# Unit maxima and divisions inside the first expert layer, combine's gathers into later experts' weight space, last tile reordered

**Profiler page.** The page is one execution under the profiler, slowest core; times in us unless marked ns, Lnnn a source line. Parts: engine busy times, 40 slices in busy tenths (PEclk is TensorE's granted clock), DMA queues, the critical chain, the costliest instruction groups (busy, mean ns, idle before and its releaser), DMA issues.

```text
span 548.0 us, 7825 instructions
## 1 busy us (share of the span) xinstructions
PE 440.1 (80%) x1911; PEld 287.4 (52%) x1919; DVE 455.3 (83%) x780; ACT 243.6 (44%) x470; POOL 210.6 (38%) x245
## 2 busy tenths in 40 slices
PE   0886617999999999922577899995789999999984
PEld 0664403566655665511464666672455655656553
DVE  3999886889999999986678699667889979989963
ACT  4211423455444445436644345563358856523221
POOL 4434003887566666457318555158100100000000
PEclk9979756999999999965559899997899999999998
DMA  7991101221111111137692223220000000000000
GB/s 259 444 426 71 38 0 31 87 86 39 48 48 38 38 38 38 38 101 232 216 395 106 86 85 108 81 71 17 1 0 0 1 2 0 10 19 10 10 11 19
DMA packets 20758, 45.88 MB, mean 84 GB/s; under 512 B 3138, under 2 KB 14275, under 8 KB 20227
## 3 DMA queue, kind: packets, MB, share of 16 engines
q1 hardware_dynamic: 15458, 32.80, 16.1%
q0 software_dynamic: 4128, 11.80, 7.6%
q10 hardware_dynamic: 1152, 1.05, 0.6%
HBM read 37.39 MB, written 8.26 MB: 83 GB/s over the span
## 4 chain that ended last, share of the span: by engine, by line
PE 53%; DVE 27%; issue 7%; POOL 4%; ACT 4%; DMA 3%; DVEq 1%; SPq 0%; POOLq 0%; ACTq 0%
PE psA L642 16%; PE psB L642 14%; PE psY L642 12%; PE psH L590 6%; DVE spare L1304 3%; DVE later L1264 2%; DVE big L1470 2%; PE psX L590 2%; POOL big L551 2%; DVE both_b L1497 1%; DMA v_cb<-side_in 1%; POOL slots L501 1%; DVE later L1295 1%; DVE qs L1451 1%; DVE spare L1295 1%
## 5 line engine op out<-in xcount | busy, mean ns | idle before, releaser
L642 PE MATMUL psA<-big,xgT 128*128 (+3 forms) x213 | 84.1, 510 | 1.2 <-ACT xgT L954 1.0
L642 PE MATMUL psB<-big,xgT 128*128 (+3 forms) x220 | 81.0, 479 | 0.0
L642 PE MATMUL psY<-big,hT_b 128*128 (+3 forms) x280 | 67.2, 380 | 1.5 <-ACT hT_b L967 0.8
L642 PEld LDWEIGHTS psB<-big,xgT 128*128 128x128 f32 (+1 forms) x220 | 36.5, 166 | 35.8 <-issue 25.2
L642 PEld LDWEIGHTS psY<-big,hT_b 128*128 128x128 f32 (+1 forms) x280 | 50.3, 190 | 7.9 <-issue 1.5
L954 ACT ACTIVATE xgT<-psX 128x256 f32<-128x256 f32 (+1 forms) x55 | 20.9, 379 | 72.0 <-PE psX L590 72.0
L642 PEld LDWEIGHTS psA<-big,xgT 128*128 128x128 f32 (+1 forms) x220 | 34.8, 173 | 25.7 <-issue 17.1
L1278 DVE RECIPROCAL acc<-acc 128x256 f32<-128x256 f32 x24 | 41.8, 1742 | 1.3 <-POOL acc L435 1.1
L573 POOL TENSOR_TENSOR v_cb<-ek,ratio (+1 forms) x16 | 10.7, 686 | 79.3 <-ACT ek L1218 78.4
L435 POOL TENSOR_TENSOR acc<-acc,ratio 128x256 f32<-128x256 f32 x24 | 24.2, 1007 | 41.2 <-DVE acc L1272 41.1
L455 POOL DMA_INDIRECT xg<-c_rows,token_of x23 | 24.6, 1070 | 38.8 <-DVE token_of L1386 27.6
(11 more groups left out here) (276 smaller groups left out, 1031.0 us busy)
## 6 DMA issues: line engine op xcount, KB each, us to landing
big<-w_in SPq DMA_DIRECT2D x3, 4096.0 KB, 27.1
big<-w_in SPq DMA_DIRECT2D x6, 704.0 KB, 10.4
spare<-w3q_in POOLq DMA_DIRECT2D x12, 256.0 KB, 3.0
ys<-y_b SPq DMA_DIRECT2D x23, 128.0 KB, 2.5
big<-w_in SPq DMA_DIRECT2D x3, 768.0 KB, 11.5
big<-w_in SPq DMA_DIRECT2D x6, 352.0 KB, 3.7
big<-w_in SPq DMA_DIRECT2D x3, 384.0 KB, 5.6
x_tok<-x_in SPq DMA_DIRECT2D x1, 1024.0 KB, 9.5
```

Of the source, the lines that this page charges most:

```text
L642: mm = pe.matmul(ps, a, b, start=(i == 0), stop=(i == len(terms) - 1))
```

**Timings so far.**

- median of three runs: 549.08 us (548.29 to 549.75)
- profiled execution: its time: 549.8 us
- profiled execution: its span: 548.0 us
- busy in the span: TensorE, VectorE, ScalarE, GpSimd: 440.1, 455.3, 243.6, 210.6 us
- TensorE in 240 to 270 us: 8.16 of 30 us
- VectorE in 240 to 270 us: 20.08 of 30 us

**Computes.**

```python
x = x + _L0_ffn_ref(_L0_cond_ref(x, side, side, ...), ...)   # 8 experts, top 2
x = x + _L1_ffn_ref(_L1_cond_ref(x, side, side, ...), ...)   # 8 experts, top 1, and a shared one
x = x + _L2_ffn_ref(_L2_cond_ref(x, side, side, ...), ...)   # quantised, scale per row
x = x + _L3_ffn_ref(_L3_cond_ref(x, side, side, ...), ...)   # quantised, scale per block of 32

# in _L0_ffn_ref
h = jax.nn.silu(jnp.einsum('th,efh->etf', x, w1)) * jnp.einsum('th,efh->etf', x, w3)
y = jnp.einsum('etf,ehf->eth', h, w2)
coef = (jax.nn.one_hot(sel, 8) * mult[..., None]).sum(axis=1)
out = jnp.einsum('te,eth->th', coef, y)

# in _L2_ffn_ref, for each weight matrix
Wr = W[:, idx]
w_scale = jnp.max(jnp.abs(Wr), axis=1, keepdims=True) / 448.0
qw = _fp8(Wr / w_scale)
y = qx * scale_x @ (qw * w_scale).T * scale
```

**Modification.** The maxima of the five units and one computation of all scales move into VectorE's work of the first expert layer, and the divisions and absolute values into ScalarE's, with the divided values written in place and a buffer of absolute values for each unit. The gathered result rows go into the weight space of the second layer's experts from the third on, whose loads then wait for combine's end; the gathers start once the first layer's results are stored. The five results are made three ahead of combine and two inside it. GpSimd's last scatter and first split move behind the third and fourth unit's results. In the last tile the absolute values no longer wait for the previous tile's down product, and transposes and products of the halves are interleaved.

```diff
         wt_m = spare[:, 2048:2048 + WU // 2].bitcast(BF16)
-        w2_m = [wt_m, acc[:, 0, :].bitcast(BF16)]
+        w2_m = [spare[:, i:i + CH].bitcast(BF16) for i in (0, CH, 3 * TIME + 2, 6 * TIME + 2, 7 * TIME + 2)]
         wr, wr_m = spare[:, 1024:1024 + F2], spare[:, 1728:1728 + F2 // 2].bitcast(BF16)
...
-        back_a, back_b = v_cb[:, :, :], ek
+        back_a, back_b = (w1_1[:, k, 3:E + 1, :].rearrange("p e f -> p (e f)")[:, 0:TILES * CH]
+                          .rearrange("p (t c) -> p t c", t=TILES) for k in range(KT))
         back1 = w1_1[:, 0, 1:E + 1, :].rearrange("p e f -> p (e f)")[:, 0:TILES * CH]\
...
         wq_rounded = sem("layer3_units_rounded")
+        w2_largest = sem("layer2_units_largest_known")
         w2_scaled, w2_rounded = sem("layer2_units_scaled"), sem("layer2_units_rounded")
...
                 sp.wait_ge(gathered[t], 32)
+                if e0 >= 3:
+                    sp.wait_ge(gather_used, TILES)
                 for src, dst in ((w1_1_in, w1_1), (w3_1_in, w3_1), (w2_1_in, w2_1)):
...
             pool.wait_ge(euk_exp, EUK0 + (LAYERS - 1) * KT)
+            def gather_back(t):
+                for rows, slot in ((back_a, slot_a), (back_b, slot_b)):
+                    pool.indirect_dma_start(
+                        out=rows[:, t, :], out_offset=None, in_=ys0,
+                        in_offset=bass.IndirectOffsetOnAxis(ap=slot[:, t:t + 1].bitcast(U32), axis=0))\
+                        .then_inc(gathered[t], 16)
             for j in range(2 * GROUPS, LAYERS * GROUPS):
...
                     gather_x0(t)
+                if j == LAYERS * GROUPS - 1:
+                    pool.wait_ge(S0.y_out, 16 * T0)
+                    gather_back(0)
                 add_own_terms(j, j % GROUPS)
-            pool.wait_ge(S0.y_out, 16 * T0)
-            pool.wait_ge(grp_made, LAYERS * GROUPS)
-            pool.wait_ge(own_ready, LAYERS * GROUPS)
-            for t in range(TILES):
-                for rows, slot in ((back_a, slot_a), (back_b, slot_b)):
-                    pool.indirect_dma_start(
-                        out=rows[:, t, :], out_offset=None, in_=ys0,
-                        in_offset=bass.IndirectOffsetOnAxis(ap=slot[:, t:t + 1].bitcast(U32), axis=0))\
-                        .then_inc(gathered[t], 16)
+            for t in range(1, TILES):
+                gather_back(t)
...
             load_unit3(3, 1)
-            for t in range(TILES // 2, TILES):
+            for t in range(TILES // 2, TILES - 1):
                 scatter1(t)
+            unit3_result(2, 0)
+            load_unit3(4, 0)
+            scatter1(TILES - 1)
...
             pool.wait_ge(wq_kept, U2)
+            unit3_result(3, 1)
+            load_unit3(5, 1)
             split_unit2(0)
             assert U2 == U3 // 2 - 1
-            with pool.Fori(2, U3 // 2) as pair:
-                steps.enter(pair - 2, 1)
+            with pool.Fori(3, U3 // 2) as pair:
+                steps.enter(pair - 3, 1)
                 for i in range(2):
...
                     load_unit3(2 * pair + i, i)
-                split_unit2(pair - 1)
-            steps.leave(U3 // 2 - 2)
+                split_unit2(pair - 2)
+            steps.leave(U3 // 2 - 3)
+            split_unit2(U2 - 1)
             unit3_result(U3 - 2, 0)
...
-            for i in range(2):
-                js = range(i * J3 // 2, (i + 1) * J3 // 2)
+            def last_turn(i):
                 pe.wait_ge(S23.h_sb, 2 * TILES + i)
-                pe.wait_ge(S23.hT_sb, 2 * TILES - 1 + i)
-                for j in js:
+                pe.wait_ge(S23.hT_sb, 2 * TILES - 1)
+                for j in range(i * J3 // 2, (i + 1) * J3 // 2):
                     mm = turn(psH[:, j * P:(j + 1) * P], h_q[:, j * P:(j + 1) * P])
                 mm.then_inc(S23.hT_ps, 1)
-                pe.wait_ge(S23.hT_sb, 2 * TILES + i)
-                pe.wait_ge(S23.y_sb, 2 * TILES - 1)
+            def last_down(js):
                 for j in js:
                     mm = pe.matmul(psY[:, :], hT_w[:, j, :], L3[3](j, P)[0], start=(j == 0), stop=(j == J3 - 1))
+                return mm
+            last_turn(0)
+            pe.wait_ge(S23.hT_sb, 2 * TILES)
+            pe.wait_ge(S23.y_sb, 2 * TILES - 1)
+            last_down(range(0, J3 // 4))
+            last_turn(1)
+            last_down(range(J3 // 4, J3 // 2))
+            pe.wait_ge(S23.hT_sb, 2 * TILES + 1)
+            mm = last_down(range(J3 // 2, J3))
             mm.then_inc(S23.y_ps, 1)
...
+            FIRST2 = GROUPS + 7
+            ROWS2 = [slice(r * CH, (r + 1) * CH) for r in range(2)]
+            def divide_unit2(u):
+                act.wait_ge(w2_scaled, 1)
+                for r, c in enumerate(ROWS2):
+                    q = 2 * u + r
+                    act.activation(w2_m[u][:, c], raw2[:, q, :], ACT.Abs, scale=qs[:, 0, q:q + 1])
+                    done = act.activation(raw2[:, q, :], raw2[:, q, :], ACT.Copy, scale=qs[:, 2, q:q + 1])
+                done.then_inc(wq_abs, 1)
             def kept(t, layer):
...
                 lo, hi = (layer - 1) * GROUPS + 2, layer * GROUPS + 2
-                with act.Fori(lo, min(hi, T0 - 1)) as t:
+                if layer == 1:
+                    with act.Fori(lo, hi) as t:
+                        step0(t, kept(t, layer))
+                    continue
+                for t in range(lo, min(hi, T0 - 1)):
                     step0(t, kept(t, layer))
+                    if FIRST2 <= t < FIRST2 + U2:
+                        divide_unit2(t - FIRST2)
             step0(T0 - 1, kept(T0 - 1, LAYERS - 1), last=True)
...
-            ROWS2 = [slice(r * CH, (r + 1) * CH) for r in range(2)]
-            def divide_unit2(u):
-                act.wait_ge(w2_scaled, u + 1)
-                for r, c in enumerate(ROWS2):
-                    q = 16 * (u % 2) + r
-                    act.activation(wt[u % 2][:, c], raw2[:, 2 * u + r, :], ACT.Copy, scale=qs[:, 2, q:q + 1])
-                    done = act.activation(w2_m[u % 2][:, c], raw2[:, 2 * u + r, :], ACT.Abs, scale=qs[:, 0, q:q + 1])
-                done.then_inc(wq_abs, 1)
             def result_unit2(u):
...
                 for r, c in enumerate(ROWS2):
-                    q = 16 * (u % 2) + r
-                    done = act.activation(wq[:, c], wt[u % 2][:, c], ACT.Copy, scale=qs[:, 1, q:q + 1])
+                    q = 2 * u + r
+                    done = act.activation(wq[:, c], raw2[:, q, :], ACT.Copy, scale=qs[:, 1, q:q + 1])
                 done.then_inc(wq_made, 1)
-            divide_unit2(0)
-            divide_unit2(1)
-            for u in range(U2 - 1):
+            for u in range(3):
                 result_unit2(u)
-                if u + 2 < U2:
-                    divide_unit2(u + 2)
                 keep_unit2(u)
...
                     keep_cT(1, t - 2)
-                if t == 0:
-                    result_unit2(U2 - 1)
-                    keep_unit2(U2 - 1)
+                if 3 + t < U2:
+                    result_unit2(3 + t)
+                    keep_unit2(3 + t)
                 if t == TILES // 2:
...
             keep_hT(S23, 2 * TILES - 2, hT_w, F3)
-            act.wait_ge(S23.y_ps, 2 * TILES - 1)
             halves = [slice(i * F3 // 2, (i + 1) * F3 // 2) for i in range(2)]
...
                 act.activation(h_m[:, c], q_b[:, c], ACT.Abs, scale=ROUND).then_inc(h_abs, 1)
+            act.wait_ge(S23.y_ps, 2 * TILES - 1)
             for i, c in enumerate(halves):
...
             group_and_h0(GROUPS, 0, first=True)
+            def largest2(u):
+                dve.wait_ge(ld_raw2, 16 * 2 * U2)
+                dve.tensor_reduce(out=qs[:, 0, 2 * u:2 * u + 2], in_=raw2[:, 2 * u:2 * u + 2, :], axis=AX.X, op=ALU.max,
+                                  apply_absolute_value=True).then_inc(w2_largest, 1)
+            def scales2():
+                q = slice(0, 2 * U2)
+                dve.wait_ge(w2_largest, U2)
+                link(ts(qs[:, 1, q], qs[:, 0, q], 1.0 / FP8_MAX, None, ALU.mult))
+                link(dve.reciprocal(qs[:, 2, q], qs[:, 1, q]))
+                ts(qs[:, 0, q], qs[:, 2, q], ROUND, None, ALU.mult).then_inc(w2_scaled, 1)
             for layer, g0, g1 in ((1, 1, GROUPS), (2, 0, GROUPS), (3, 0, GROUPS - 1)):
+                if layer == 2:
+                    for g in range(g0, g1):
+                        group_and_h0(layer * GROUPS + g, g)
+                        if g < U2:
+                            largest2(g)
+                        elif g == U2:
+                            scales2()
+                    continue
                 with dve.Fori(g0, g1) as g:
...
-            def scale_unit2(u):
-                if u >= 2:
-                    dve.wait_ge(wq_made, u - 1)
-                q = slice(16 * (u % 2), 16 * (u % 2) + 2)
-                link(dve.tensor_reduce(out=qs[:, 0, q], in_=raw2[:, 2 * u:2 * u + 2, :], axis=AX.X, op=ALU.max,
-                                       apply_absolute_value=True))
```

(18 more changed lines are left out.)

**Outcome.** Change in run time: -2.9%.

The changed kernel took 533.33 us (median of four runs, 531.91 to 533.48) against 548.79 us before (median of four, 548.29 to 549.75): a ratio of 0.971 with a 95% interval of 0.9689 to 0.9732, 15.5 us less. The profiled execution of the changed kernel was the fastest of the four, 531.91 us, with a span of 530.3 us.

What follows compares the result with a forecast made beforehand. The prediction took combine to be held up by ScalarE's five serial units, with further waits in the second expert layer and last tile; 2 - 9 - 3.5 - 3 = -13.5 gave 535.6, taken as 535.5 us, range 530.5 to 542.

Steps and rivals of the forecast that it cites:

- The maxima cost about 2 us in the first expert layer, the divisions nothing: In the first expert layer's loop, five maxima with scales cost VectorE about 2 us; ScalarE's divisions cost nothing.
- The feared slow way: Strongest slower case: five first-layer steps stretched some 11.5 us, late expert loads cancel combine's gain; near 552 us, slower 0.03.
- Combine ends near 266 instead of 275 us, 9 us won: Between the expert layers, ScalarE no longer works through five units before the sigmoids; combine ends near 266, 9 us won.
- the gathers land near 263 us: Between the layers, two gathers come early, fourteen follow the last group's additions at about 243 and last 18 us.
- The expert weights may wait for combine: Second expert layer's weight loads wait for combine, but are needed only at its fifth tile, more than 30 us later.
- The third unit's result comes 3.5 us earlier: In the second expert layer, GpSimd's last scatter and split come behind the third unit, removing TensorE's wait: 3.5 us won.
- The last tile gives 3 us: In the last tile, the first half is ready 1.8 us earlier and transposes overlap products: 3 us won.

**Why the prediction was right.**

The main cause of the 15.5 us, and its largest part, is that the five weight units' maxima, divisions and absolute values left the way from the first expert layer to the second: with that part put back alone the changed kernel took 540.58 us instead of 533.33, and with that part alone the kernel before fell from 548.97 to 542.52 us. By the same test, each part put back alone, the last tile's new order gives some 4 us, GpSimd's new order some 2 us, and the early gathers nothing that could be measured in the whole (533.51 us). These add up to 13.6 of the 15.5 us; the rest is not assigned, and the medians are not good to much better than a microsecond each. The forecast was 535.5 us in a range of 530.5 to 542; measured were 533.33, from 548.79. Its steps in turn:

- *The maxima cost about 2 us in the first expert layer, the divisions nothing.* About 1 us too dear: the layer was 1.2 us longer in the changed kernel's profile, and 0.95 us in the kernel with the units alone. VectorE's timeline in the changed kernel (start, duration, engine, line, operation) shows how; line 1523 is the product of gate and up, 1607 a maximum, 1614 the first of the scales. Before, the products of gate and up followed one another every 6.36 us; with the maxima:

```profile
139.94 0.66 DVE L1523 TENSOR_TENSOR both_b<-both_b,psB 128x512 f32<-128x512 f32 x1
...
144.06 0.66 DVE L1607 TENSOR_REDUCE qs<-r 128x2 f32<-128x512 f32 x1
...
146.80 0.66 DVE L1523 TENSOR_TENSOR both_b<-both_b,psB 128x512 f32<-128x512 f32 x1
...
153.17 0.66 DVE L1523 TENSOR_TENSOR both_b<-both_b,psB 128x512 f32<-128x512 f32 x1
...
172.30 0.66 DVE L1523 TENSOR_TENSOR both_b<-both_b,psB 128x512 f32<-128x512 f32 x1
176.43 0.63 DVE L1614 TENSOR_SCALAR qs<-qs 128x10 f32<-128x10 f32 x1
...
179.24 0.66 DVE L1523 TENSOR_TENSOR both_b<-both_b,psB 128x512 f32<-128x512 f32 x1
```

  The first step with a maximum takes 6.86 us, the next four 6.37 to 6.38, and the step with the three scale operations 6.94. So the first maximum cost 0.5 us and the four others together less than 0.1. In part they went into VectorE's idle time, as three steps with a maximum (first row, changed kernel) show beside three steps of the kernel before (second row; length, then busy time and instructions of TensorE, its weight loads, VectorE, ScalarE and GpSimd, granted clock, DMA share, GB/s):

```profile
153.17:172.30 19.13, 18.78 (x74) 11.44 (x73) 18.92 (x26) 8.61 (x18) 12.44 (x13) 1.00 0.13 41
147.70:166.78 19.08, 18.87 (x74) 11.51 (x73) 17.90 (x23) 8.55 (x18) 12.11 (x13) 1.00 0.16 41
```

  VectorE's idle time falls from 1.18 to 0.21 us in three steps, and the steps are 0.05 us longer in all. Its busy time rises by 1.02 us only, though three maxima last 0.66 us each, so its other instructions took less time beside them. Why the first maximum did not go in as the others did, no run shows. The divisions cost nothing that shows: the two steps after 179.24 take 6.27 us each, with ScalarE busy 19.49 of 30 us. The feared slow way, five steps each stretched by a reduction and its divisions and late expert loads on top, did not come; its terms as named (11.5 us more in the layer, 9 us of combine lost again, 3.5 and 3 us won) add up to about 554 us from 549.1, and not to the 552 that was written.

- *Combine ends near 266 instead of 275 us, 9 us won.* Right in size: the way from the recurrence's last reciprocal to the end of the second layer's routing fell from 45.72 to 36.85 us, by 8.87, with the last addition of combine starting at 265.28 us. It was right to put this on ScalarE's serial work. The forecast let the gathers land near 263 us and combine end just behind them; that share was wrong, and in so far the 266 us were luck. With the gathers early and the units late, this way was as long as before (45.72 us); with the gathers late and the units early it was 1.14 us longer than in the changed kernel, and the whole took 533.51 us. In the changed kernel no addition of combine waits for a gather. What bounded combine before was its first sigmoid, which stood behind the five units' divisions and four of their results; it started at 253.22 us after the change, and before it at

```profile
264.70 0.42 ACT L1089 ACTIVATE ek<-x_tok 128x256 f32<-128x256 f32 x1
```

  Counted from the last reciprocal it came 11.0 us earlier (12.8 us instead of 23.8), the last addition 8.9 us. The additions then took 12.1 us instead of 9.9, with two units' results among them instead of one. One piece of the way to the first sigmoid is the load of ScalarE's function table for the sigmoid, 1.28 us in both profiles. The Trainium skill, page "ScalarE: Activation LUTs", section "What ACT_TABLE_LOAD costs", states about 1283 ns for such a load; the trace agrees.

- *The expert weights may wait for combine.* Right: TensorE's only wait for a transfer in the second layer was the fifth tile's for its own gathered rows, 0.78 us, and none was for weights.

- *The third unit's result comes 3.5 us earlier.* The mechanism was right. The wait fell from 3.68 to 0.23 us; with the eighth scatter and the first split put back ahead of it the wait was 4.40 us, the second expert layer 3.21 us longer, the whole 2.1 us.

- *The last tile gives 3 us.* Right in sign, too small: 5.0 us of the profile (the quantised layers from first to last tile 161.41 to 156.43 us), and 4.1 us by the medians of the run with the old last tile. What was mis-sized is this term: it counted the first half's being 1.8 us earlier and the overlap, and took TensorE's clock as given. The kernel before, its previous down product, the first half's transposes and the first half's products:

```profile
530.44 3.72 PE L642 MATMUL psY<-r,big 128*128 128x256 f32 x16 [1.11 <-ACT big L967]
...
537.07 0.66 PE L590 MATMUL psH<-ident,big 128*128 128x128 f32 x4 [2.90 <-DVE big L1447]
538.41 3.67 PE L922 MATMUL psY<-r,big 128*128 128x256 f32 x8 [0.69 <-ACT big L1249]
```

  Before, the first half's products took 3.67 us at a granted clock of 0.51 to 0.54, after TensorE had been idle for 2.9 us, where the same eight of the second half took 1.99. In all three kernels with the old order they were slow (3.67, 3.11 and 2.97 us); in none of the four with the new order did a product of the last tile run at half the clock. The product before the last tile took 5.41 us in the changed kernel instead of 3.72, at half the clock for a part; with the old last tile put back it took 5.41 us too, so that is not the new order's doing. Compared under this same slow product, the first half's products began 3.1 us earlier with the new order (8.8 us after the previous tile's transposes instead of 11.9), and from there to the last addition it took 1.9 us less (4.8 instead of 6.7).

The sum of the terms as forecast was -13.5 us; the profile's ledger is +1.22 - 8.87 - 3.37 - 4.98 = -16.00 us, the medians give -15.5 (the signed terms are the first expert layer, the way to the second one, the second one, and the quantised layers with the last tile). Two errors of about 1 and 2 us, the maxima's cost and the last tile, had the same sign, so the kernel came out 2 us faster than the likeliest case.

**What to carry to other kernels.**

When work between two stages is serial, ask which engine's first instruction releases the next stage, and move what stands ahead of it; starting transfers earlier is worth nothing while something else holds their reader. Small work put into a loop can find room in the idle time of its engine, here 0.4 us a step, and then it costs far less than its duration: compare the distance between steps, not the sum of durations. At the end of this kernel, an operation that waited for a product only because of the order in which it was written cost twice: by the wait, and by the products behind it, which ran slow after TensorE's idle time in all three kernels with that order.

**What was not expected of the hardware.**

Where the granted clock of TensorE falls is not settled by what the engines do just before, as far as two traces show it. Busy time by stretch (length, busy time and instructions of TensorE, its weight loads, VectorE, ScalarE and GpSimd, granted clock, DMA share, GB/s); of the kernel before, 10 us ahead of the last tile but one's transposes, these transposes up to the product behind them, and that product's first 2 us:

```profile
518.24:528.24 10.00, 9.26 (x31) 5.32 (x29) 6.26 (x9) 1.97 (x2) 0.00 (x0) 1.00 0.04 13
528.24:530.44 2.20, 1.09 (x8) 0.85 (x8) 2.10 (x4) 1.02 (x1) 0.00 (x0) 1.00 0.03 7
530.44:532.44 2.00, 2.00 (x9) 1.79 (x10) 1.86 (x6) 0.00 (x0) 0.00 (x0) 1.00 0.00 0
```

The same three stretches of the changed kernel:

```profile
504.02:514.02 10.00, 9.27 (x30) 5.34 (x29) 6.25 (x9) 1.97 (x3) 0.00 (x0) 1.00 0.04 13
514.02:516.22 2.20, 1.09 (x8) 0.85 (x8) 2.10 (x4) 1.02 (x1) 0.00 (x0) 1.00 0.05 11
516.22:518.22 2.00, 1.99 (x5) 1.64 (x6) 1.86 (x6) 0.63 (x1) 0.00 (x0) 0.53 0.00 0
```

The engines are busy alike in both, to 0.02 us, and then TensorE runs at 2.4 GHz (granted clock 1.00) before and nearly all the time at 1.2 GHz (0.53) after. That product took 5.40 to 5.41 us in the five kernels with parts put back or moved alone as well. The kernel before has a slow stretch early in the quantised layers instead:

```profile
392.00:394.00 2.00, 2.00 (x7) 0.79 (x6) 1.67 (x8) 1.02 (x3) 0.00 (x0) 0.50 0.00 0
```

Its second quantised step there takes 8.99 us, and 7.38 to 7.45 in the six other kernels profiled here, none of which has a slow stretch at that step. This is the 1.54 us by which the kernel before took longer than the changed one from the first quantised tile to the last but one, though nothing was changed there. What moves the slow stretch, no run shows. The Trainium skill, page "TensorE: Matmul & The Clock Gate", section "Part 1: The HAM clock gate", states that the number of slow matmuls differs from run to run of one kernel. Each kernel left one trace here, so no trace shows this of one kernel; the mean granted clock of seven executions of the kernel before, 0.903 to 0.913, agrees with it. For such a kernel a difference of 1.5 us in one stretch of one profile is no evidence until it is read together with its neighbours.
